# Attention and routed experts on one core: a new opening, another order on GpSimd, bfloat16 ranks, and exponent scores from 32 rows of keys

## The chip, the cores and the metric

One core of one Trainium2 chip runs the whole kernel. The metric is the device time of one execution in microseconds, from three runs; lower is better.

## The reference

The input is 16 batches (B) of 128 tokens (S) with 256 features (H), and a context of 128 rows of 64 features for each batch. Two steps follow one another, each with a residual.

```python
x = x + xattn(layernorm(x), ctx, ctx)   # 32 query heads of 8 features, 8 key/value heads; softmax over 128 keys
x = x + ffn(layernorm(x))               # router of 32 experts, top 4 by softmax, weights renormalised
# expert: h = silu(x @ gate.T) * (x @ up.T); y = h @ down.T   (256 -> 96 -> 256)
```

The context is both keys and values and is not projected. Four query heads share one key head.

## The kernel before, in words

**Stages.** The program has an attention and routing stage (the first 208 us of the span) and an expert stage (the rest). The first goes through the batches as a software pipeline: `pipeline` calls `turn(b)` of every engine for b = -3 to 18, and in one turn each engine works for several batches at once (for the maxima of batch b+1, the exponentials of b, the routing of b-2 and b-3). Each turn has eight steps u. The order inside a turn is written out by hand for each engine, and semaphores tie the engines together.

**Attention of a batch.** Keys lie as columns, in groups of 32 rows for each of four heads (QUAD): 24 rows hold a high and a low part of the eight features, one row carries the row maximum, the rest is zero. `kdiag` holds them block by block on the diagonal (head j in rows 32j to 32j+31), so that one matmul with 128 rows gives the scores of four heads. TensorE (PE in the profile) makes two kinds of scores. `scores_for_max` (L532) has the queries as weights and gives scores with keys along the free side; VectorE (DVE) takes the maximum over keys (`take_max`, L771) straight into the query rows. `queries_for_exp` (L507) transposes the queries again, now with the maximum in them. `scores_for_exp` (L542) has one head's block of `kdiag` as weights (128 rows, of which 32 are not zero) and the queries as moving data, and ScalarE (ACT) takes the exponential from PSUM (`exponentials`, L1102). There are two PSUM banks for either kind. `sum_values` (L555) multiplies by values and a column of ones, four heads in four column strips of 32; ScalarE copies the sums (L1108), TensorE transposes them back (L564), VectorE divides (L776, L787), and GpSimd (POOL) adds to x (L342).

**Routing of a batch.** VectorE and GpSimd make the second norm (L797 to L818, the seed of the square root by `seed_norm2`, L1240, on GpSimd); TensorE transposes (L573) and makes the logits (L579); VectorE takes the top four and a one-hot matrix `hot` in bfloat16 (`choose`, L832 to L843). `route_rank` (L587, L588) counts how many choices of each expert come before this one: four matmuls with `reached` and, with one row, a matmul in float32 of a row of ones with `hist`, the counts of the batches before. VectorE turns that into slot numbers (`places`, L859, L864), ScalarE keeps the counts (`keep_counts`, L1143), and GpSimd scatters the normalised rows to DRAM by four indirect DMAs (`scatter_rows`, L1251), after `name_rows` (L1262) has put the tokens' numbers behind them.

**Opening.** The sync engine (SP) loads keys, x, the constants and the context in a fixed order (L392 to L415). VectorE rounds the keys of the first four batches (`high_keys`, L718), GpSimd makes the remainder (`low_keys`, L1217), VectorE joins them (`join_parts`, L724), and SP copies each batch's keys to `kdiag` by four DMAs (`diagonal`, L374). The first norm is made for four batches together (`norm1`, L739 to L759, its seed on GpSimd in `seed_norm1`, L1223). TensorE fills its waiting time with 16 matmuls of an identity (`keep_busy`, L594). The norms of the third and the fourth group are made in turns 0 and 3 (`NORMS_AT`).

**GpSimd's turn.** It runs in this order: `low_part` of batch b+2 (L1231), the seed of a norm in turns 0 and 3, the third and the fourth scatter of b-4, `name_rows` of b-3, `low_keys` in turns 0 to 2, the first scatter of b-3, `add` of b-1, the second scatter of b-3, `seed_norm2` of b-1.

**Experts.** 95 pages of 128 rows are loaded, transposed (L660), multiplied (L666 to L687) and scattered back (L1300); VectorE adds four results to each token (`combine`, L1036), for the last batch from four DMAs that SP issues one after the other (L476).

Of the kernel before, what the change touches and what calls it, by code (L numbers as in the profile page):

```python
# [158 lines left out]
def xattn_moe(nc, x, x_by_group, ctx_rows, ctx_k, const, router_t, gate_up, down, out):  # L159
    with ExitStack() as stack:  # L160
# [16 lines left out]
        reached = sb("reached", [P, P], BF16)  # L177
        x2 = sb("x2", [P, B, H])
# [35 lines left out]
        hist = sb("hist", [1, B + 1, E])  # L214
# [53 lines left out]
        krows_v = Steps(sem("krows_v"), "high low rows")  # L268
        kdiag_in = [sem(f"kdiag_in{r}") for r in range(UNROLL)]
# [18 lines left out]
        rank_done = sem("rank_done")  # L288
# [22 lines left out]
        zero, one, end = Idx(0, 0), Idx(0, 1), Idx(0, B - 1)  # L311
# [33 lines left out]
        def _(sp):  # L345
# [55 lines left out]
            sp.wait_ge(zeroed_v, 1)  # L401
            diagonal(Idx(0, 0))
# [62 lines left out]
            def load_results(b):  # L465
# [8 lines left out]
                if b.k == B - 1:  # L474
                    for k in range(TOP_K):
                        sp.dma_start(res[:, b.slot, k, :], res_v[b.k, :, k * H:(k + 1) * H]).then_inc(last_in[k], 16)  # L476
                    return
# [24 lines left out]
        def _(pe):  # L502
# [33 lines left out]
            def scores_for_exp(b, h):  # L536
# [45 lines left out]
            def route_rank(b):  # L582
                pe.wait_ge(choose_v.sem, choose_v.at("hot", b))
                if live(b.plus(-1)):
                    pe.wait_ge(hist_kept, b.times(1))
                for k in range(TOP_K):
# [37 lines left out]
            pe.wait_ge(zeroed_v, 5)  # L624
# [8 lines left out]
            nc.tensor.matmul(ps[:, 6, :], ones[0:1, :], hist[0:1, 1:B + 1, :].rearrange("p b e -> p (b e)"),  # L633
# [73 lines left out]
        def _(dve):  # L707
# [12 lines left out]
            def join_parts(c):  # L720

                raw = chunk_keys(c)
                dve.wait_ge(krows_v.sem, krows_v.at("low", Idx(0, c)))
                nc.vector.scalar_tensor_tensor(raw.bitcast(F32R), khigh[:, :].bitcast(F32), cst[:, C_SPLIT:C_SPLIT + 1], raw,  # L724
                                               ALU.mult, ALU.add).then_inc(krows_v.sem, 1)

# [93 lines left out]
            def choose(b, name):  # L820
# [16 lines left out]
                if name == "hot":  # L837
                    w("idx")
                    if live(b.plus(-2)):
                        alone(dve)  # L840
                        dve.wait_ge(place_v.sem, place_v.at("at", b.plus(-2)))
# [10 lines left out]
            def places(b, name):  # L852
# [8 lines left out]
                if name == "pos":  # L861
                    dve.wait_ge(place_v.sem, place_v.at("at", b))
                    with nc.allow_low_precision(reason="one term isn't zero, and it is a whole number"):
                        nc.vector.reduce_sum(pos[:, b.slot, :], at[:, :, :], AX).then_inc(place_v.sem, 1)  # L864

            def turn(b):

                b1, b2, b3 = b.plus(-1), b.plus(-2), b.plus(-3)
                for u in range(KVH):
# [20 lines left out]
                    if u == 2:  # L890
                        do(places, b3, "pos")
                    if u == 4:
# [16 lines left out]
            nc.vector.tensor_copy(hist[0:1, 0, :], cst[0:1, C_START:C_START + E]).then_inc(zeroed_v, 1)  # L909
            dve.wait_ge(zeroed_v, 6)  # L910
            for name in norm1_v.names:
                if name == "sq":
                    join_parts(0)
                norm1(0, name)
# [153 lines left out]
        def _(act):  # L1068
# [71 lines left out]
            def keep_counts(b):  # L1140

                act.wait_ge(place_v.sem, place_v.at("at", b))
                nc.scalar.copy(hist[0:1, b.plus(1).one(), :].rearrange("p o e -> p (o e)"), rank_ps[0:1, :]).then_inc(hist_kept, 1)  # L1143

            def turn(b):
                for u in range(KVH):
                    do(exponentials, b, u)
# [58 lines left out]

        @block.gpsimd
        def _(pool):
# [4 lines left out]
            def low_keys(c):  # L1213

                pool.wait_ge(krows_v.sem, krows_v.at("high", Idx(0, c)))
                raw = chunk_keys(c)
                nc.gpsimd.tensor_scalar(raw, raw, cst[:, C_SPLIT + 1:C_SPLIT + 2], cst[:, C_SPLIT + 2:C_SPLIT + 3],  # L1217
# [138 lines left out]
```

## Time and profile before

| what | us |
|---|---|
| median of 3 runs | 365.33 (363.32 to 365.61) |
| the profiled execution's own time | 367.11 |
| its span, first to last instruction | 365.3 |
| PE busy (share of the span) | 320.7 (88%) |
| DVE busy | 272.4 (75%) |
| ACT busy | 261.6 (72%) |
| POOL busy | 216.1 (59%) |

Busy times are sums over the span. The profiled execution is 1.8 us longer than its span and as much above the median of the runs. PE is the matmul side of TensorE, PEld its weight loads, which run beside matmuls where they can. A matmul's row in the timeline goes from its start to its modelled end, so that the rows of a stream overlap.

### The profile page before, as it was taken

Reading aid. Unit: us, or ns where it says so; the run is one execution under the profiler, and the core shown is the slowest. Engines: PE = TensorE matmul, PEld = TensorE weight load, DVE = VectorE, ACT = ScalarE, POOL = GpSimd, SP = SyncE. Lnnn points to the kernel's source line nnn. Section 1 sums busy time; section 2 is a strip of 40 time slices with the busy share of each in tenths; the row PEclk is TensorE's granted clock in tenths of the full one; section 3 lists DMA queues with packets and bytes.
Section 4 is the critical chain, followed back from the end, with each engine's and each line's share of the span. In section 5 each row is a group of like instructions: output and inputs, shape, how many; then the busy total and the mean of one; then the engine's idle time right before and its main releaser. Section 6 shows DMA issues by size and latency. Waiting matters only on the chain.

```text
span 365.3 us, 10044 instructions
## 1 busy us (share of the span) xinstructions
PE 320.7 (88%) x2109; PEld 247.4 (68%) x2110; DVE 272.4 (75%) x1050; ACT 261.6 (72%) x737; POOL 216.1 (59%) x269
## 2 busy tenths in 40 slices
PE   0798989699999999999988689999999988989950
PEld 0564555466666666666555578999998977979940
DVE  5679999578888888888564557776656967887874
ACT  1158888589999999998855546777777766767740
POOL 1524231756666766665676407777776666776770
PEclk9989999989999999999997889999999999999995
DMA  7769811122676699621222355656667778777643
GB/s 249 182 196 314 274 30 31 47 75 89 200 218 209 185 302 273 184 88 60 76 75 91 100 152 151 200 179 190 198 208 261 232 250 260 250 233 226 206 141 120
DMA packets 46214, 63.97 MB, mean 175 GB/s; under 512 B 9683, under 2 KB 36702, under 8 KB 46176
## 3 DMA queue, kind: packets, MB, share of 16 engines
q1 hardware_dynamic: 38544, 46.47, 43.2%
q0 software_dynamic: 7632, 17.07, 13.4%
q8 instruction: 15, 0.25, 0.3%
q14 instruction: 23, 0.19, 0.2%
HBM read 37.93 MB, written 27.53 MB: 179 GB/s over the span
## 4 chain that ended last, share of the span: by engine, by line
PE 63%; issue 12%; DVE 8%; POOL 8%; DMA 6%; ACT 2%; POOLq 1%; SPq 0%; DVEq 0%; ACTq 0%
PE ps L666 14%; PE ps L532 8%; PE ps L555 6%; PE ps L542 6%; PE ps L660 5%; PE ps L507 4%; POOL slots L1251 4%; PE ps L687 3%; PE ps L564 3%; PE ps L684 3%; PE ps L672 3%; PE ps L685 3%; DMA results<-probs,dest 2%; DMA cst<-const 2%; DVE qrow L771 2%
## 5 line engine op out<-in xcount | busy, mean ns | idle before, releaser
L1300 POOL DMA_INDIRECT results<-probs,dest x95 | 100.6, 1059 | 49.7 <-issue 26.2
L771 DVE TENSOR_REDUCE qrow<-ps 128x4 fp32r<-128x512 f32 x128 | 87.1, 685 | 17.9 <-PE ps L532 17.1
L1251 POOL DMA_INDIRECT slots<-slotrow,pos x64 | 64.7, 1011 | 36.5 <-issue 21.5
L1102 ACT ACTIVATE probs<-ps 128x512 f32<-128x512 f32 x128 | 74.8, 598 | 9.8 <-PE ps L542 8.7
L666 PE MATMUL ps<-guw,probs 128*128 (+1 forms) x380 | 78.1, 329 | 0.0
L532 PE MATMUL ps<-scoring 128*128 128x512 f32 x128 | 60.7, 474 | 5.6 <-DVE qrow L771 4.8
L666 PEld LDWEIGHTS ps<-guw,probs 128*128 128x128 f32 x380 | 59.9, 191 | 0.1
L542 PE MATMUL ps<-scoring 128*128 128x512 f32 x128 | 51.7, 406 | 0.1
L532 PEld LDWEIGHTS ps<-scoring 128*128 128x128 f32 x128 | 24.6, 193 | 37.0 <-DVE qrow L771 24.8
L1018 DVE TENSOR_TENSOR probs<-probs,ps 128x96 f32<-128x96 f32 x95 | 24.1, 253 | 31.1 <-ACT probs L1183 28.2
L1189 ACT COPY probs<-ps 128x256 f32<-128x256 f32 x95 | 35.4, 373 | 13.8 <-PE ps L687 8.6
L1199 ACT COPY probs<-ps 128x256 f32<-128x256 f32 x95 | 35.9, 378 | 5.8 <-PE ps L660 5.8
L660 PE MATMUL ps<-cst,krows 128*128 128x128 f32 x190 | 37.0, 276 | 3.0 <-DMA krows<-slots 3.0
L1183 ACT ACTIVATE probs<-ps 128x96 f32<-128x96 f32 x95 | 23.9, 251 | 20.7 <-PE ps L666 16.2
L507 PEld LDWEIGHTS ps<-identr,qrow 128*128 128x128 f32 x256 | 28.8, 145 | 11.0 <-issue 5.1
L684 PE MATMUL ps<-scoring,hidt 96*128 (+1 forms) x95 | 34.8, 366 | 1.4 <-ACT hidt L1195 1.3
L555 PE MATMUL ps<-probs,vals 128*9 128x512 f32 x256 | 33.5, 595 | 0.2 <-ACT probs L1102 0.2
L1036 DVE SCALAR_TENSOR_TENSOR x<-qrow,wt,x 128x256 f32 (+1 forms) x64 | 30.8, 484 | 3.3 <-DMA qrow<-results 1.8
L507 PE MATMUL ps<-identr,qrow 128*128 128x128 f32 x256 | 30.0, 243 | 3.3 <-POOL vals L1236 2.1
L594 PE MATMUL ps<-identr 128*128 128x512 f32 x67 | 24.7, 508 | 9.1 <-DVE reached L908 9.1
L672 PE MATMUL ps<-cst,probs 128*96 128x128 f32 x95 | 26.1, 274 | 4.2 <-DVE probs L1018 4.2
L687 PE MATMUL ps<-scoring,hidt 96*128 (+1 forms) x95 | 28.9, 304 | 0.8 <-DVE hidt L1025 0.6
(119 smaller groups left out, 619.1 us busy)
## 6 DMA issues: line engine op xcount, KB each, us to landing
krows<-slots SPq DMA_DIRECT2D x95, 132.0 KB
qrow<-results SPq DMA_DIRECT2D x15, 512.0 KB, 4.1
guw<-gate_up SPq DMA_DIRECT2D x16, 384.0 KB
slots<-cst SPq DMA_DIRECT2D x4, 1056.0 KB, 9.9
dw<-down SPq DMA_DIRECT2D x8, 384.0 KB
krows<-ctx_k SPq DMA_DIRECT2D x4, 512.0 KB, 4.7
x<-x_in_dram SPq DMA_DIRECT2D x4, 512.0 KB, 5.0
xn<-x_by_group SPq DMA_DIRECT2D x16, 128.0 KB, 2.9
```

The source lines that it names most:

```text
L507: last = nc.tensor.transpose(qt_ps[q][:, g * S:(g + 1) * S].bitcast(F32R), src, identr[:, :])
L532: nc.tensor.matmul(max_ps[u % 2], qtmax[:, b.k % 2, q, g, :], kdiag[:, b.slot, q, :, :].rearrange("p j t -> p (j t)"), start=True, stop=Tr ...
L542: nc.tensor.matmul(exp_ps[h % 2], kdiag[:, b.slot, q, j, :], qtexp[:, b.k % 2, q, :, :].rearrange("p g s -> p (g s)"), start=True, stop=Tr ...
L555: last = nc.tensor.matmul(pv_ps[32 * j:32 * j + VC, :], vals[:, b.slot, h, :], probs[:, h, :], start=True, stop=True)
L660: last = nc.tensor.transpose(pxt_ps[t.k % 2][:, c * P:(c + 1) * P], page[:, t.slot, c * P:(c + 1) * P], ident)
L666: last = nc.tensor.matmul(gu_ps[t.k % 2], pxt[:, t.k % 2, c, :], tile_of(guw[:, c, :, :], expert[t.k]), start=c == 0, stop=c == CH - 1)
L684: nc.tensor.matmul(y_ps[t.k % 2], hidt[:, t.k % 2, 0, :], high, start=True, stop=False)
L687: nc.tensor.matmul(y_ps[t.k % 2], hidt[:, t.k % 2, 1, :], high, start=False, stop=True).then_inc(y_done, 1)
L771: nc.vector.reduce_max(qrow[:, b.slot, q, g, :, 3, 0], max_ps[u % 2].rearrange("p (j t) -> p j t", t=S), AX).then_inc(max_taken, 1)
L1102: nc.scalar.activation(probs[:, h, :], exp_ps[h % 2], ACT.Exp, scale=SCALE).then_inc(exp_taken, 1)
L1251: nc.gpsimd.indirect_dma_start(slots, bass.IndirectOffsetOnAxis(pos[:, b.slot, k:k + 1], 0), slotrow[:, b.slot, :], None).then_inc(scatter ...
L1300: nc.gpsimd.indirect_dma_start(results, bass.IndirectOffsetOnAxis(dest[:, t.slot:t.slot + 1], 0), yout[:, t.slot, :], None, bounds_check=N ...
```

## The change

Four edits go together.

1. **Scores for the exponentials.** Each matmul of `scores_for_exp` takes only the 32 rows of keys and queries that belong to its head. Two heads are issued one behind the other at even steps u, on TensorE and, for the exponentials, on ScalarE.
2. **Ranks.** The counts before a batch come from `sofar`, a bfloat16 running sum of `hot` that VectorE keeps (`count`), by four matmuls with a matrix of ones, and a fifth adds the start of each expert's region. The one-row float32 matmul is gone.
3. **Opening.** VectorE makes the first norm up to its seed before it waits for the constants. It writes the first batch's `kdiag` itself, by four instructions of 32 rows, in place of four DMAs. GpSimd makes the norm's seed ahead of `low_keys`, which is cut in two.
4. **GpSimd's order, and the end.** The seed of a norm goes behind `add`; `name_rows` goes to the end of the turn, one batch earlier; the seed of the second norm group goes from turn -3 to turn -2. ScalarE issues the last two of the four loads of the last results.

```diff
@@ SP
-            sp.wait_ge(zeroed_v, 1)
-            diagonal(Idx(0, 0))
@@ PE scores_for_exp
-                nc.tensor.matmul(exp_ps[h % 2], kdiag[:, b.slot, q, j, :],
-                                 qtexp[:, b.k % 2, q, :, :].rearrange("p g s -> p (g s)"),
+                rows = slice(32 * j, 32 * j + 32)
+                nc.tensor.matmul(exp_ps[h % 2], kdiag[rows, b.slot, q, j, :],
+                                 qtexp[rows, b.k % 2, q, :, :].rearrange("p g s -> p (g s)"),
@@ PE route_rank
+                    pe.wait_ge(counted, b.times(1))
...
-                nc.tensor.matmul(rank_ps, ones[0:1, :], hist[0:1, b.one(), :].rearrange("p o e -> p (o e)"),
-                                 start=False, stop=True).then_inc(rank_done, 1)
+                for k in range(TOP_K):
+                    nc.tensor.matmul(rank_ps, every[:, :], sofar[:, k, :], start=False, stop=False)
+                nc.tensor.matmul(rank_ps, every[:, :], regions[:, :], start=False, stop=True).then_inc(rank_done, 1)
@@ PE turn
-                    do(scores_for_exp, b, u)
+                    if u % 2 == 0:
+                        do(scores_for_exp, b, u)
+                        do(scores_for_exp, b, u + 1)
...
-            pe.wait_ge(zeroed_v, 5)
+            pe.wait_ge(zeroed_v, 4)
@@ DVE
+            def first_diagonal():
+                dve.wait_ge(first_low, 1)
+                dve.wait_ge(zeroed_v, 1)
+                for j in range(QUAD):
+                    rows = slice(32 * j, 32 * j + 32)
+                    high = khigh[rows, 0:NQ * S].bitcast(F32).rearrange("p (q t) -> p q t", q=NQ)
+                    nc.vector.scalar_tensor_tensor(kdiag[rows, 0, :, j, :], high, cst[rows, C_SPLIT:C_SPLIT + 1], krows[rows, 0, :, :],
+                                                   ALU.mult, ALU.add).then_inc(kdiag_in[0], 16)
+            def count(b):
+                dve.wait_ge(rank_done, b.times(1, 1))
...
+                nc.vector.tensor_tensor(sofar[:, :, :], sofar[:, :, :], hot[:, b.k % 2, :, :], ALU.add).then_inc(counted, 1)
@@ DVE opening
             high_keys(0)
+            for name in norm1_v.names[:-4]:
+                norm1(0, name)
             dve.wait_ge(const_in, 16)
             nc.vector.tensor_copy(identr[:, :], ident).then_inc(zeroed_v, 1)
+            for name in norm1_v.names[-4:]:
+                norm1(0, name)
+            first_diagonal()
+            join_parts(0)
             nc.vector.tensor_copy(reached[:, :], cst[:, C_REACHED:C_REACHED + P]).then_inc(zeroed_v, 1)
...
@@ ACT turn
-                    do(exponentials, b, u)
+                    if u % 2 == 0:
+                        do(exponentials, b, u)
+                        do(exponentials, b, u + 1)
@@ POOL turn
-                if b.k in NORMS_AT:
-                    seed_norm1(NORMS_AT[b.k])
-                if b.k == -3:
+                if b.k == -2:
                     seed_norm1(1)
...
-                do(name_rows, b.plus(-3))
...
                 if b.k < B:
                     do(add, b.plus(-1))
+                if b.k in NORMS_AT:
+                    seed_norm1(NORMS_AT[b.k])
                 do(scatter_rows, b.plus(-3), 1)
                 do(seed_norm2, b.plus(-1))
+                if b.k < B:
+                    do(name_rows, b.plus(-2))
...
@@ POOL opening
             pool.wait_ge(zeroed_p, 3)
+            seed_norm1(0)
             pool.wait_ge(const_in, 16)
             low_keys(0)
-            seed_norm1(0)
```

## Rows read from the trace of the kernel before

**Rows 1.** Windows: stretch, length, busy us (instructions) by engine, granted clock, DMA.

```profile
core 0: us, PE busy (x) PEld busy (x) DVE busy (x) ACT busy (x) POOL busy (x), PEclk, DMA share, GB/s
54.00:64.00 10.00, 9.49 (x61) 5.46 (x61) 9.73 (x33) 8.53 (x21) 1.52 (x4) 1.00 0.11 29
84.00:174.00 90.00, 90.00 (x635) 59.64 (x635) 75.77 (x235) 83.84 (x197) 59.16 (x91) 1.00 0.59 181
129.38:138.95 9.57, 9.57 (x71) 6.46 (x70) 8.05 (x25) 9.02 (x22) 6.45 (x11) 1.00 1.01 290
```

**Rows 2.** Chain of waits: start, length, what; first value sums of turns 5 and 15.

```profile
81.47 0.98 PE ps L555 x8
...
176.72 0.97 PE ps L555 x8
```

**Rows 3.** Timeline of TensorE in turn 10: start, length (us), engine, line, operation.

```profile
129.81 0.61 PE L555 MATMUL ps<-probs,vals 128*9 128x512 f32 x4
...
131.22 0.27 PE L587 MATMUL ps<-hot,reached 128*128 128x32 bf16 x4
131.41 0.41 PE L588 MATMUL ps<-hist,cst 1*128 x2
131.75 0.50 PE L532 MATMUL ps<-scoring 128*128 128x512 f32 x1
132.08 0.39 PE L542 MATMUL ps<-scoring 128*128 128x512 f32 x1
132.31 0.39 PE L532 MATMUL ps<-scoring 128*128 128x512 f32 x1
```

**Rows 4.** Timeline of TensorE's weight loads (PEld) in the same stretch.

```profile
131.52 0.18 PEld L588 LDWEIGHTS ps<-hist,cst 1*128 1x128 f32 x1
...
131.85 0.19 PEld L542 LDWEIGHTS ps<-scoring 128*128 128x128 f32 x1
```

**Rows 5.** Timeline of TensorE in the opening; in brackets its idle time before, and the releaser.

```profile
9.15 6.67 PE L594 MATMUL ps<-identr 128*128 128x512 f32 x16 [9.15 <-DVE reached L908]
17.95 0.98 PE L507 MATMUL ps<-identr,qrow 128*128 128x128 f32 x8 [2.14 <-POOL vals L1236]
19.22 0.76 PE L532 MATMUL ps<-scoring 128*128 128x512 f32 x1 [0.29 <-ACT scoring L1092]
```

**Rows 6.** DMA issues by line: KB each, us from issue to landing.

```profile
ctx<-ctx_rows SPq DMA_DIRECT2D x1, 512.0 KB, 8.2
```

**Rows 7.** Timeline of turns 0, 3 and 4: GpSimd, VectorE and TensorE.

```profile
32.31 1.01 POOL L1223 TENSOR_TENSOR seed<-ve,neghalf 128x4 f32<-128x4 f32 x1 [7.42 <-DVE ve L745]
34.55 1.74 DVE L724 SCALAR_TENSOR_TENSOR krows<-guw,cst,krows 128x1024 fp32r<-128x1024 f32 x1
...
64.32 1.02 POOL L1223 TENSOR_TENSOR seed<-ve,neghalf 128x4 f32<-128x4 f32 x1 [6.79 <-DVE ve L745]
66.78 1.05 PE L555 MATMUL ps<-probs,vals 128*9 128x512 f32 x8
67.81 0.74 POOL L342 TENSOR_TENSOR x<-x,att 128x256 f32<-128x256 f32 x1
70.36 0.50 PE L532 MATMUL ps<-scoring 128*128 128x512 f32 x1 [2.54 <-DVE qrow L771]
73.83 0.63 PE L542 MATMUL ps<-scoring 128*128 128x512 f32 x1
```

**Rows 8.** Groups by line over the span: busy us, mean ns, idle before.

```profile
L843 DVE TENSOR_TENSOR hot<-topidx,cst 128x128 bf16<-128x128 uint32 x16 | 5.0, 316 | 2.3 <-DVE topidx L836 0.4
```

**Rows 9.** Chain of waits from 168 to 214 us: shares by line.

```profile
by line: POOL slots L1251 28.3%; issue 18.2%; PE ps L555 6.4%; DMA slots<-slotrow,pos 6.2%; PE ps L542 5.5%; DMA krows<-slots 5.2%; PE ps L532 5.0%; PE ps L666 4.4%; POOL seed L1240 2.5%; PE ps L660 2.0%; PE ps L507 1.9%; PE ps L564 1.9%; P
```

**Rows 10.** Timeline of GpSimd in turn 17.

```profile
194.29 0.98 POOL L1251 DMA_INDIRECT slots<-slotrow,pos  x1 [0.92 <-POOL slotrow L1262]
```

**Rows 11.** Timeline of the last results: their loads on SP's queue, their sums on VectorE.

```profile
357.44 1.75 SPq L476 DMA_DIRECT2D qrow<-results  x4
...
359.76 2.25 DVE L1036 SCALAR_TENSOR_TENSOR x<-qrow,wt,x 128x256 f32<-128x256 f32 x4 [1.13 <-DMA qrow<-results]
```

More of the change, by code:

```diff
@@ L268, in xattn_moe @@
         krows_v = Steps(sem("krows_v"), "high low rows")
+        first_low = sem("first_low")
         kdiag_in = [sem(f"kdiag_in{r}") for r in range(UNROLL)]
@@ L310, in xattn_moe @@
         block = stack.enter_context(nc.Block())
-        zero, one, end = Idx(0, 0), Idx(0, 1), Idx(0, B - 1)
+        zero, end = Idx(0, 0), Idx(0, B - 1)
         def attention(eng, turn):
@@ L474, in load_results @@
                 if b.k == B - 1:
-                    for k in range(TOP_K):
+                    for k in range(TOP_K // 2):
                         sp.dma_start(res[:, b.slot, k, :], res_v[b.k, :, k * H:(k + 1) * H]).then_inc(last_in[k], 16)
@@ L632, in _ @@
             pe.wait_ge(sums_copied, NQ * B)
-            nc.tensor.matmul(ps[:, 6, :], ones[0:1, :], hist[0:1, 1:B + 1, :].rearrange("p b e -> p (b e)"),
+            nc.tensor.matmul(ps[:, 6, :], ones[0:1, :], hist[0:1, :, :].rearrange("p b e -> p (b e)"),
                              start=True, stop=True).then_inc(hist_t, 1)
@@ L840, in choose @@
                         alone(dve)
-                        dve.wait_ge(place_v.sem, place_v.at("at", b.plus(-2)))
+                        dve.wait_ge(counted, b.times(1, -1))
                     sel = topidx[:, b.k % 2, 0:TOP_K].unsqueeze(2).broadcast_to([P, TOP_K, E])
@@ L864, in places @@
                         nc.vector.reduce_sum(pos[:, b.slot, :], at[:, :, :], AX).then_inc(place_v.sem, 1)
+            def count(b):
+                dve.wait_ge(rank_done, b.times(1, 1))
+                if live(b.plus(-1)):
+                    alone(dve)
+                    dve.wait_ge(counted, b.times(1))
+                nc.vector.tensor_tensor(sofar[:, :, :], sofar[:, :, :], hot[:, b.k % 2, :, :], ALU.add).then_inc(counted, 1)
             def turn(b):
@@ L891, in turn @@
                         do(places, b3, "pos")
+                        do(count, b3)
                     if u == 4:
@@ L1205, in _ @@
             experts(act, expert_turn)
+            for k in range(PAGES - RING, PAGES):
+                t = Idx(0, k, RING)
+                act.wait_ge(y_out[t.slot], t.turns(16, 16))
+                alone(act)
+            act.wait_ge(summed, TOP_K * (B - UNROLL))
+            alone(act)
+            last = results.rearrange("(b s k) h -> b s (k h)", s=S, k=TOP_K)[B - 1]
+            for k in range(TOP_K // 2, TOP_K):
+                act.dma_start(res[:, end.slot, k, :], last[:, k * H:(k + 1) * H]).then_inc(last_in[k], 16)
         @block.gpsimd
@@ L1215, in low_keys @@
                 pool.wait_ge(krows_v.sem, krows_v.at("high", Idx(0, c)))
-                raw = chunk_keys(c)
-                nc.gpsimd.tensor_scalar(raw, raw, cst[:, C_SPLIT + 1:C_SPLIT + 2], cst[:, C_SPLIT + 2:C_SPLIT + 3],
-                                        ALU.mult, ALU.add).then_inc(krows_v.sem, 1)
+                for raw, done in ((chunk_keys(0)[:, 0:NQ * S], first_low), (chunk_keys(0)[:, NQ * S:], krows_v.sem)) if c == 0 else (
+                        (chunk_keys(c), krows_v.sem),):
+                    nc.gpsimd.tensor_scalar(raw, raw, cst[:, C_SPLIT + 1:C_SPLIT + 2], cst[:, C_SPLIT + 2:C_SPLIT + 3],
+                                            ALU.mult, ALU.add).then_inc(done, 1)
             def seed_norm1(c):
```

31 lines of the change are left out of this document (19 added, 12 removed).

## Prediction

> **What bounds the kernel now.** I read the windows by stage first. From 84 to 174 us TensorE is busy in all 90.00 us; ScalarE is next with 83.84 and VectorE has 75.77 [rows 1]. The chain of waits says the same: in this stretch it holds TensorE alone, and the first value sums of turns 5 and 15 stand 176.72 - 81.47 = 95.25 us apart, 9.53 for each of ten turns [rows 2]. A turn taken by itself has ScalarE at 9.02 of 9.57 [rows 1]: time saved on TensorE is worth some 0.4 us a turn and no more, while time added there counts in full. Earlier another engine leads: from 54 to 64 us VectorE is busy for 9.73 of 10 us and TensorE waits now and then [rows 1]. Third, the timeline of the two places where TensorE stands idle: the opening, whose first transpose starts at 17.95 [rows 5], and turn 4 [rows 7]. After some 180 us the chain follows GpSimd's scatters, one behind the other [rows 9], and from 208 us the experts, which the change leaves alone up to the last loads.
>
> **Exponent scores.** What decides is the price of going from matmuls of 128 rows to matmuls of 32 rows and back. The trace has a relative: the one-row matmul of the ranks, L588. In an undisturbed stream matmuls of 512 columns start 0.23 apart (132.08, 132.31), and the load for the next one runs beside the one before: L542's load starts at 131.85, while L532 lasts until 132.25 [rows 3, 4]. Around L588 it does not. L587 ends at 131.49 and L588 starts at 131.41; L588 ends at 131.82 and the next L532 at 131.75 starts together with its load [rows 3]. So each change of shape waits for the end of the work before it, less 0.07 us. A score row lasts 0.39 instead of the pitch of 0.23; its successor can start 0.39 - 0.07 = 0.32 after it, and its own load, no longer hidden, adds 0.10 (131.75 to 132.08 is 0.33, not 0.23). That is 0.42 - 0.23 = 0.19 for a change, 0.38 for the two around a pair.
>
> Against that the two heads of a pair lie in different rows and banks and may run side by side, as the four value sums in four column strips do: four matmuls of some 0.6 us each fit into 0.61 [rows 3]. The second head still needs its own load. Two such loads of L588 follow 0.11 apart (131.41, 131.52) [rows 3, 4]. So the second starts 0.11 behind the first instead of 0.23 and gains 0.12. A pair costs 0.38 - 0.12 = +0.26. Bounds: if the loads also go side by side, the gain is 0.22 and the pair costs +0.16; if the two heads run one after the other, +0.38. I take +0.26, as L588's loads are the nearest row. Four pairs make +1.04 a turn.
>
> **Ranks.** From the start of L587 to the working start of the next scores (131.75 + 0.10) are 0.63 us [rows 3]. Nine bfloat16 matmuls in its place follow 0.03 apart (four in 0.27, of which 0.18 is one), so 0.27, and some 0.06 for the next load: 0.33. This saves 0.30, and bounds are 0.20 to 0.36. VectorE gets one `count` a batch, between 0 (it hides) and the 0.32 of L843, a larger operation on 128 columns [rows 8]. It falls into VectorE's 1.5 us of slack in a full turn [rows 1] and waits for a rank that is already there; the next one-hot matrix but one waits for it five steps later.
>
> TensorE's turn therefore grows by 1.04 - 0.30 = 0.74, to 10.27 (bounds 0.28 to 1.32). ScalarE's 9.02 fit into it, and its copies only move one exponential later. I count eleven such turns, 4 to 14: +8.1. In turns 0 to 3 VectorE covers part of it; TensorE has some half a microsecond free there [rows 1], so I take 0.4 of 0.74 each, +1.6 (0 to 3).
>
> **Opening.** Now GpSimd's first norm stands behind the constants and the low keys, and the first transpose waits for GpSimd until 17.95 [rows 5]. Afterwards VectorE's norm starts some 3 us earlier, behind the keys, and the four DMAs for the first diagonal leave SP's queue, so the three later diagonals, the query rows and x chunks behind them start earlier too. What is late next are the 16 filling matmuls, which TensorE takes in order: 9.15 + 6.67 = 15.8 [rows 5], 0.1 less because they no longer wait for L908. The context lands at 4.54 + 8.2 = 12.7 [rows 6], with GpSimd's low part behind it at 13.6, still under cover. VectorE's four diagonals, at 0.3 to 0.5 each, and the rest of the join end before 13.5, under the same cover; without it they would cost their 1.2 to 2 us. So the transposes start 2.2 earlier. The first score matmul now has a row of 0.76 in place of 0.39 [rows 3, 5]: it ran at 1.2 GHz, after TensorE had stood idle for 2.14 us. Without this gap I expect 2.4 GHz and 0.7 more. Together -2.9 (bounds -1 to -3.6).
>
> **GpSimd's order.** In turn 0 GpSimd waits 7.42 us for VectorE before a seed, with `low_keys` queued behind it, and VectorE's join, waiting for those, takes 1.74 beside them [rows 7]. With the low keys first I take -1.0 (0 to -2). In turn 3 the same seed waits until 64.32, `add` starts at 67.81 behind it and a scatter, VectorE's second norm and maxima wait for `add`, and TensorE stands idle 2.54 us, to 70.36; its scores then take 0.63 at 1.2 GHz [rows 7]. From the value sum at 66.78 to that of turn 5 at 81.47 are 14.7 us for one turn, 5.2 over the usual 9.5 [rows 2, 7]. With the seed behind `add`, its sums are there before 64 us, so I let 4.1 of the 5.2 go (bounds -2 to -5). What is late next is TensorE itself. In the closing turns 16 to 18 each `name_rows` stands in a gap of 0.92 before a scatter [rows 10]; some of that goes, -0.3 (0 to -1).
>
> **The end.** Four loads are issued within 1.75 us, and their sums follow each other in 2.25 [rows 11]; each load is there before its sum is due, so issuing two from ScalarE gains nothing. Cover gone, it is 0.4 either way.
>
> **Sum.** -2.9 - 1.0 - 4.1 - 0.3 + 8.1 + 1.6 = +1.4. The profiled execution took 367.1 (its span of 365.3 and 1.8 around it), so 368.5 for it; from the median of the runs, 365.3, the forecast is **366.7**, no measurable change. By the bounds of the pair alone it is 361.4 to 373.0: eleven turns by four pairs by 0.10 or 0.12, and some 1 in the early turns.
>
> The Trainium skill, "TensorE: Matmul & The Clock Gate", section "The mechanism" of Part 3, has a tile's weights load beside the matmuls of other row groups and gives a pack of tiles as one matmul and some 4 ns for each further tile. No row here has two row strips side by side; the loads of L588, in one strip, follow 0.11 apart. By that rule the sum would be the lower bound, 361.4.
>
> **Rivals.**
> 1. *The loads of the two heads overlap.* A pair costs +0.16, the turn grows by 0.34, so eleven turns add 3.7, the early ones 0.7: -8.3 + 4.4 = -3.9, **361.4**. For it: the loads of the four strips of L555 fit into the same 0.61; against it, those have 9 columns, not 128. This is the case of the page named above.
> 2. *No price for the shape, or the slices do not make one.* If 32 rows run in the stream like 128, TensorE saves the 0.30 of the ranks at least, and ScalarE's 9.02 and its waits set a turn of about 9.2: eleven times -0.33 is -3.6, and with -8.3 it is **353.4**. Against it: both sides of L588 [rows 3]; for it: that one has a single row and float32.
> 3. *The two heads run one after the other* (the other side). The second head waits for the first, with two changes of shape still to pay: +0.38 a pair, 1.22 a turn. Eleven turns add 13.4 and the early ones 2.6: -8.3 + 16.0 = +7.7, **373.0**. It decides as soon as a turn grows by more than 0.63, where eleven turns and the early ones pass the gains of 8.3. For it: no row has row strips side by side.
> 4. *The early gains are half eaten*, as turns 0 to 4 are bound by VectorE, with the count and the first diagonals added there: -4.2 instead of -8.3, **370.8**.
>
> **How the numbers follow.** Chances: forecast 0.38, rival 1 0.20, rival 2 0.12, rival 3 0.17, rival 4 0.13. A measurement of this kernel tells about 1% from no change, so faster is below 361.7 and slower above 369.0. Faster: rival 2 and over half of rival 1, 0.24. Slower: rival 3, most of rival 4 and some of the forecast's upper side, 0.32. Between: 0.44. The range is **357 to 374.5**; it leaves out rival 2 and the far end of rival 3. The likeliest case alone has 363 to 370.
>
> **What would show it.** In the profile after: pitch of the value sums in turns 5 to 14 (10.3; 9.9, 9.2 and 10.7 are rivals 1, 2 and 3); the starts of the two L542 of a pair (0.11 apart; near 0 and 0.23 for rivals 1 and 3); a gap of some 0.4 before and behind a pair; the first transposes at 15.7; no idle TensorE over 1 us in turns 3 and 4 and scores of 0.39 throughout. The forecast is wrong if the turn is under 9.8 or over 10.7, or if the first value sum of turn 4 comes later than 66.

## The result and the profile after

The changed kernel takes 362.92 us (median of 20 runs, 360.28 to 367.12), the kernel before 367.1 in 20 runs (363.32 to 368.94). The ratio is 0.9892, 95% interval 0.9861 to 0.9924: 1.1% faster, some 4 us. The forecast was 366.7 and no measurable change. Its range holds the measured time, its direction is wrong, and the time is near that of the first rival, 361.4. The forecast started from 365.3, the median of three runs; as changes, +1.4 was forecast and -4.2 measured. Of rows_only below, two of four executions, the profiled one among them, were slow (380.09 and 382.26 against 374.0): its ratio is that of the other two, and of its profile only the turns are read, at a granted clock of 1.00.

Where the time went shows best in the two profiled executions (spans 365.3 and 359.4), cut at events that both have: the first of the eight value sums (L555 before, L558 after) at step 0 of turns 1, 5 and 15, and the first page transpose of the experts (L660, L669). Starts in us from the span's start; the last column is made of the prediction's own terms.

| stretch | before | after | difference | predicted |
|---|---|---|---|---|
| start to turn 1 | 34.84 | 33.15 | -1.7 | -2.9 - 1.0 + 0.4 = -3.5 |
| turn 1 to turn 5 | 46.56 | 43.30 | -3.3 | -4.1 + 1.2 + 0.7 = -2.2 |
| turn 5 to turn 15 (ten turns) | 95.25 | 99.07 | +3.8 | +7.4 |
| turn 15 to the first page transpose | 33.07 | 29.98 | -3.1 | -0.3 |
| from there to the end | 155.56 | 153.91 | -1.6 | 0 |
| span | 365.28 | 359.41 | -5.9 | +1.4 |

**The steady turns.** First the windows of the profile after: stretch, length, busy us (instructions) by engine, granted clock, DMA.

```profile
core 0: us, PE busy (x) PEld busy (x) DVE busy (x) ACT busy (x) POOL busy (x), PEclk, DMA share, GB/s
84.00:174.00 90.00, 89.79 (x642) 49.59 (x640) 74.07 (x237) 81.16 (x187) 57.10 (x88) 1.00 0.57 177
136.20:146.10 9.90, 9.90 (x76) 5.49 (x79) 8.17 (x27) 9.16 (x23) 6.46 (x11) 1.00 0.59 187
```

TensorE still bounds the turns, as in [rows 1], but a turn takes 9.90 and not the 10.27 of the sum. Next the chain of waits (start, length, what; a step of TensorE's runs from the end of the matmuls before to its own end): the value sums of turns 5 and 15, which answer to [rows 2], and one turn with its four pairs, L545 x2.

```profile
76.52 0.98 PE ps L558 x8
...
138.18 0.32 PE ps L534
138.51 0.43 PE ps L545 x2
138.94 0.43 PE ps L534
...
140.44 0.43 PE ps L545 x2
140.87 0.37 PE ps L576 x2
...
142.89 0.43 PE ps L545 x2
143.32 0.47 PE ps L509 x4
...
145.11 0.43 PE ps L545 x2
145.54 0.58 PE ps L567 x4
...
175.59 0.98 PE ps L558 x8
```

99.07 us for ten turns are 9.91 a turn, +0.38 over the 9.53 of before. Each pair holds the chain for 0.43, less than two heads at the pitch of 0.23, and the step behind it is longer than elsewhere. TensorE's timeline (start, length, engine, line, operation) shows the places of [rows 3] and [rows 5]: the opening, the value sums of turn 4 (at 65.16, before the 66 of the prediction's last test), the ranks and one pair.

```profile
9.32 5.76 PE L601 MATMUL ps<-identr 128*128 128x512 f32 x16 [9.32 <-DVE identr L938]
14.93 0.84 PE L509 MATMUL ps<-identr,qrow 128*128 128x128 f32 x8
16.20 0.47 PE L534 MATMUL ps<-scoring 128*128 128x512 f32 x1 [0.43 <-ACT scoring L1125]
...
18.50 0.51 PE L534 MATMUL ps<-scoring 128*128 128x512 f32 x1 [1.14 <-DVE qrow L791]
...
65.16 1.04 PE L558 MATMUL ps<-probs,vals 128*9 128x512 f32 x8
...
137.79 0.26 PE L593 MATMUL ps<-hot,reached 128*128 128x32 bf16 x4
137.91 0.25 PE L595 MATMUL ps<-sofar,every 128*128 128x32 bf16 x4
138.01 0.18 PE L596 MATMUL ps<-regions,every 128*128 128x32 bf16 x1
138.03 0.47 PE L534 MATMUL ps<-scoring 128*128 128x512 f32 x1
138.44 0.50 PE L545 MATMUL ps<-scoring 32*128 32x512 f32 x2
138.87 0.50 PE L534 MATMUL ps<-scoring 128*128 128x512 f32 x1
```

The weight loads beside them, which answer to [rows 4]:

```profile
138.01 0.19 PEld L534 LDWEIGHTS ps<-scoring 128*128 128x128 f32 x1
138.43 0.18 PEld L545 LDWEIGHTS ps<-scoring 32*128 32x128 f32 x2 [0.24 <-issue]
138.87 0.19 PEld L534 LDWEIGHTS ps<-scoring 128*128 128x128 f32 x1 [0.25 <-issue]
```

The two heads of a pair are one row each: two loads in 0.18, the length of one, and two matmuls in 0.50. Their starts are 0.003 apart. On both sides the waits are there, as foreseen: the pair starts 0.41 after the scores ahead of it (138.03 to 138.44), and the next matmul 0.43 after the pair (to 138.87), together with its own load; 0.42 was worked out for each. The nine matmuls of the ranks take 0.24 from start to the next scores (137.79 to 138.03).

**Opening and turn 4.** The transposes start at 14.93 instead of 17.95 [rows 5], the filling matmuls run through in 5.76 instead of 6.67, and the first scores take 0.47 in place of 0.76 (but see the last section on both). But the next scores but one stand 1.14 for a maximum. VectorE's timeline says why:

```profile
15.96 1.41 DVE L759 BATCH_NORM_STATS2 bn<-x 128x6 f32<-128x256 f32 x4
...
17.76 2.57 DVE L791 TENSOR_REDUCE qrow<-ps 128x4 fp32r<-128x512 f32 x4
```

The statistics of the second four blocks hold VectorE until 17.76. GpSimd's timeline answers to [rows 7] and [rows 10]: `add` (L346), then the seed without any wait, and in the closing turns the two copies of `name_rows` (L1308) for later turns and a scatter that follows 0.17 behind, without the gap of 0.92.

```profile
61.79 0.73 POOL L346 TENSOR_TENSOR x<-x,att 128x256 f32<-128x256 f32 x1 [0.21 <-DVE att L807]
62.63 1.05 POOL L1269 TENSOR_TENSOR seed<-ve,neghalf 128x4 f32<-128x4 f32 x1
...
188.49 0.31 POOL L1308 COPY slotrow<-cst 128x4 f32<-128x4 f32 x2
188.97 1.05 POOL L1297 DMA_INDIRECT slots<-slotrow,pos  x1 [0.17 <-issue]
```

**The end.** The timeline of SP's and ScalarE's queues and of VectorE, against [rows 11]:

```profile
351.93 0.80 SPq L478 DMA_DIRECT2D qrow<-results  x2
352.02 0.87 ACTq L1250 DMA_DIRECT2D qrow<-results  x2
...
355.22 1.66 DVE L1069 SCALAR_TENSOR_TENSOR x<-qrow,wt,x 128x256 f32<-128x256 f32 x3 [0.42 <-DMA qrow<-results]
```

All loads are issued by 352.9, 0.96 after the first, in place of 1.75. The last sum ends 4.95 after the first issue (356.88 - 351.93), before 4.57 (362.01 - 357.44). Nothing is gained there.

### The profile page after: what moved, and what is told of

The parts are those of the page before. It is cut to its first block, busy times and chain, and to the rows that moved or that the text cites. A ratio compares the mean times of both kernels' runs of the same rounds, so it can differ in the third digit from the quotient of the medians.

```text
span 359.4 us, 10176 instructions
## 1 busy us (share of the span) xinstructions
PE 318.0 (88%) x2157; PEld 229.0 (64%) x2158; DVE 276.4 (77%) x1072; ACT 262.3 (73%) x737; POOL 213.8 (59%) x270
## 4 chain that ended last, share of the span: by engine, by line
PE 56%; DMA 11%; DVE 11%; issue 10%; POOL 7%; ACT 2%; POOLq 1%; DVEq 0%; SPq 0%; ACTq 0%
PE ps L675 11%; PE ps L534 9%; DMA results<-probs,dest 8%; PE ps L558 7%; PE ps L545 5%; PE ps L509 4%; PE ps L669 4%; POOL slots L1297 4%; DVE qrow L791 3%; PE ps L567 3%; PE ps L696 3%; PE ps L693 2%; PE ps L681 2%; PE ps L694 2%; DMA x<-x_in_dram 2%
## 5 line engine op out<-in xcount | busy, mean ns | idle before, releaser
L1297 POOL DMA_INDIRECT slots<-slotrow,pos x64 | 63.7, 995 | 44.3 <-issue 23.6
L1135 ACT ACTIVATE probs<-ps 128x512 f32<-128x512 f32 x128 | 69.3, 593 | 7.4 <-PE ps L545 6.1
L534 PE MATMUL ps<-scoring 128*128 128x512 f32 x128 | 58.4, 474 | 3.5 <-DVE qrow L791 2.8
L534 PEld LDWEIGHTS ps<-scoring 128*128 128x128 f32 x128 | 22.9, 187 | 36.4 <-DVE qrow L791 19.8
L669 PE MATMUL ps<-cst,krows 128*128 128x128 f32 x190 | 36.4, 272 | 3.0 <-DMA krows<-slots 3.0
L545 PE MATMUL ps<-scoring 32*128 32x512 f32 x128 | 32.7, 494 | 1.1 <-ACT scoring L1129 1.0
L558 PE MATMUL ps<-probs,vals 128*9 128x512 f32 x256 | 33.5, 595 | 0.2 <-ACT probs L1135 0.2
L509 PEld LDWEIGHTS ps<-identr,qrow 128*128 128x128 f32 x256 | 27.4, 144 | 9.6 <-issue 6.9
L509 PE MATMUL ps<-identr,qrow 128*128 128x128 f32 x256 | 31.0, 246 | 1.7 <-DVE att L807 1.5
L601 PE MATMUL ps<-identr 128*128 128x512 f32 x67 | 21.5, 453 | 9.3 <-DVE identr L938 9.3
```

The costliest lines, as they stand in the source:

```text
L509: last = nc.tensor.transpose(qt_ps[q][:, g * S:(g + 1) * S].bitcast(F32R), src, identr[:, :])
L534: nc.tensor.matmul(max_ps[u % 2], qtmax[:, b.k % 2, q, g, :], kdiag[:, b.slot, q, :, :].rearrange("p j t -> p (j t)"), start=True, stop=Tr ...
L545: nc.tensor.matmul(exp_ps[h % 2], kdiag[rows, b.slot, q, j, :], qtexp[rows, b.k % 2, q, :, :].rearrange("p g s -> p (g s)"), start=True, s ...
L558: last = nc.tensor.matmul(pv_ps[32 * j:32 * j + VC, :], vals[:, b.slot, h, :], probs[:, h, :], start=True, stop=True)
L669: last = nc.tensor.transpose(pxt_ps[t.k % 2][:, c * P:(c + 1) * P], page[:, t.slot, c * P:(c + 1) * P], ident)
L1135: nc.scalar.activation(probs[:, h, :], exp_ps[h % 2], ACT.Exp, scale=SCALE).then_inc(exp_taken, 1)
```

## The experiments

Ten kernels were run, in three groups; ratios are to the kernel before in runs of the same group. "Pitch" is the mean turn from the value sums of turn 5 to those of turn 15 in the profiled execution.

| kernel | ratio to before [95%] | span | turn 1 | turn 5 | pitch | turn 15 to first page |
|---|---|---|---|---|---|---|
| before | 1 | 365.3 | 34.84 | 81.40 | 9.52 | 33.07 |
| after | 0.9892 [0.9861, 0.9924] | 359.4 | 33.15 | 76.45 | 9.91 | 29.98 |
| u128_alt | 0.9754 [0.9697, 0.981] | 358.3 | 32.64 | 75.33 | 9.49 | 31.88 |
| rows_only | 1.0191 [1.0125, 1.0258] | 378.3 | 35.85 | 85.24 | 10.13 | 35.04 |
| single32 | one run | 388.8 | 33.70 | 80.73 | 11.84 | 35.02 |
| same_strip | one run | 371.6 | 33.58 | 79.78 | 10.64 | 31.18 |
| pair128 | 0.975 [0.9665, 0.9836] | 357.1 | 32.93 | 75.66 | 9.69 | 30.02 |
| names_only | 0.9911 [0.9871, 0.995] | 360.2 | 34.76 | 79.33 | 9.53 | 31.92 |
| seed_only | 0.9873 [0.9775, 0.9972] | 359.5 | 35.21 | 77.37 | 9.52 | 32.68 |
| old_ranks | one run | 367.1 | 36.07 | 80.08 | 10.12 | 31.30 |
| late_stats | 0.9771 [0.9724, 0.9818] | 356.2 | 32.84 | 75.62 | 9.49 | 31.18 |
| pair_late_stats | 0.9826 [0.9783, 0.9868] | 356.8 | 33.10 | 75.85 | 9.69 | 30.62 |

**1. The changed kernel without its scores edit (u128_alt).**

```diff
-                rows = slice(32 * j, 32 * j + 32)
+                rows = slice(0, P)
...
-                    if u % 2 == 0:
-                        do(scores_for_exp, b, u)
-                        do(scores_for_exp, b, u + 1)
+                    do(scores_for_exp, b, u)
```

(and the same for `exponentials` on ScalarE.)

> The changed kernel with the scores edit undone: 128 rows, one head at each step; opening, GpSimd order and ranks stay. Theory (a pair of 32-row heads costs 0.16 us over two 128-row heads, as both changes of shape are paid and the two heads run wholly side by side): the pitch of the value sums falls from 9.91 to about 9.3 (9.53 less 0.30 of the ranks, with ScalarE's 9.0 close behind), so ten to eleven turns give back some 6 us: 0.973 of the kernel before. Rival (the 32-row pairs are a gain and the slower turn comes from elsewhere, such as the order of ScalarE or the count on VectorE): the pitch stays at 9.9 or rises to 10.2, and the time stays at 0.989 or goes above it.

Measured: 357.78 us, ratio 0.9754, pitch 9.49. So everything but the scores edit is worth some 9 us, and the scores edit costs 0.9892 - 0.9754 = 0.0138 of 367, or 5.1 us by the medians (the profiled executions, of which that of u128_alt was its longest, lie only 1.1 apart). Its turn is 9.91 - 9.49 = +0.42, or 0.10 a pair. The pitch is almost that of before (9.52), though the ranks have shrunk: in this order they, with whatever else the change does in a turn, are worth 0.03.

**2. The scores edit alone, in the kernel before (rows_only).** The inverse of the diff above.

> The kernel before with the scores edit alone (32 rows, two heads at a time). Theory: pitch 9.53 + 4 x 0.16 = 10.2 and turns 0 to 4 longer by 0.3 to 0.6 each, so some 7 to 9 us slower: 1.022 of the kernel before. Rival (the edit gains): pitch at or below 9.53, ratio at or below 1.00.

Measured: ratio 1.0191, pitch 10.13, +0.60 over before: 0.15 for each of four pairs. The edit is a loss by itself, as the prediction had it, and its price is close to the lower bound of +0.16 and not +0.26.

**3. 32 rows, one head at a step (single32).** The changed kernel, with the order of the heads of experiment 1 and the 32 rows kept.

> The changed kernel with 32 rows, but one head at each step as before, so that no two strips stand side by side. Theory (each head pays two changes of shape, 0.38 us, with nothing to set against it): pitch 9.53 - 0.30 + 8 x 0.38 = 12.3, less where a change is shared with the value sums: 12.0 to 12.3. Rival (a change of shape costs little, and that is why a pair costs 0.16): pitch 10.0 to 10.5.

Measured: pitch 11.84, so (11.84 - 9.49) / 8 = 0.29 for a lone head. That is the price of two changes of shape with nothing to set against it, a little under the 0.38 that was worked out for the two around a pair. TensorE's timeline there has the head 0.43 behind the scores and the next matmul 0.42 behind the head, each against 0.23 in an undisturbed stream [rows 3]: 0.39 on the spot.

```profile
141.60 0.50 PE L534 MATMUL ps<-scoring 128*128 128x512 f32 x1
142.03 0.49 PE L545 MATMUL ps<-scoring 32*128 32x512 f32 x1
142.45 0.53 PE L509 MATMUL ps<-identr,qrow 128*128 128x128 f32 x4
```

One head of 32 rows occupies 0.42 to 0.43 here, as two do in the changed kernel: the second head of a pair is free.

**4. Both heads of a pair in one row strip (same_strip).** Both read the rows of the pair's first head, so the scores of the odd heads are left out.

```diff
-                rows = slice(32 * j, 32 * j + 32)
+                rows = slice(64 * (j // 2), 64 * (j // 2) + 32)
```

> The changed kernel with both heads of a pair read from the same 32 rows (the rows of the first of them), so the second head's scores are those of other rows; number, shape and order of the matmuls stay. Theory (the two run side by side because they lie in different row strips): the second starts some 0.22 us behind the first, not 0.003, and the pitch grows by 4 x 0.22 to 10.8. Rival (32-row matmuls are short or overlap whatever the rows): starts and pitch stay, 9.9.

Measured: pitch 10.64, (10.64 - 9.91) / 4 = 0.18 more a pair. TensorE's timeline of a pair, its second head by itself, and then the loads:

```profile
140.21 0.73 PE L545 MATMUL ps<-scoring 32*128 32x512 f32 x2
...
140.54 0.39 PE L545 MATMUL ps<-scoring 32*128 32x512 f32 x1
```

```profile
140.21 0.29 PEld L545 LDWEIGHTS ps<-scoring 32*128 32x128 f32 x2 [0.24 <-issue]
```

In one strip the two loads take 0.29, so the second is 0.29 - 0.18 = 0.11 behind the first, as in the pair of L588 [rows 3, 4]. The second matmul starts 140.54 - 140.21 = 0.33 behind the first, and the two take 0.73 - 0.50 = 0.23 longer than one. In two strips all three differences vanish. This is the row that the prediction took for the pair, and the reason why it did not hold. Nor would it have held in one strip: 0.11 lies between the loads, 0.33 between the matmuls.

**5. 128 rows, two heads at a time (pair128).** Only the `rows` line of experiment 1.

> The changed kernel, with the scores for the exponentials reading all 128 rows again, but still for two heads at steps 0 and 2. This parts the number of rows from the order of the work. Theory A (the price is the change between shapes of matmul, 0.40 us for a pair beside scores for the maxima that begin 0.43 behind it): a pair then costs 2 x 0.214 on PE, as two single heads do, and the turn takes 9.4 to 9.6 us against 9.91 in the changed kernel, so the time is that of the version with 128 rows and single heads (its turn 9.49): 356 to 360, ratio 0.97 to 0.985. Rival B (the price is the order: ScalarE is given two heads at once and then none, or the matmuls wait for the exponentials of the head before): the turn stays at 9.8 to 10.0 and the ratio is 0.988 to 0.995.

Measured: 357.54 us, ratio 0.975, pitch 9.69. The time is theory A's, the turn neither's: it lies between, 0.20 over single heads and 0.22 under the changed kernel. The chain of waits of one turn, pairs and what follows each:

```profile
136.36 0.45 PE ps L545 x2
136.81 0.23 PE ps L534
...
138.29 0.47 PE ps L545 x2
138.76 0.22 PE ps L576 x2
...
140.61 0.47 PE ps L545 x2
141.08 0.29 PE ps L509 x4
...
142.69 0.66 PE ps L545 x2
143.35 0.44 PE ps L567 x4
```

The four pairs take 2.05 here and 4 x 0.43 = 1.72 in the changed kernel; what stands behind them takes 0.23 + 0.22 + 0.29 + 0.44 = 1.18 here and 0.43 + 0.37 + 0.47 + 0.58 = 1.85 there. So 32 rows save 0.33 in the steps of the pairs (0.20 of it in the last, whose 0.66 begins with a wait) and cost 0.67, or 0.17 a pair, in the steps behind. As a step also holds the wait ahead of it, TensorE's starts are the plainer measure: in an undisturbed stream of 128 rows, scores, two heads and the next scores take 3 x 0.23 = 0.69 from start to start [rows 3], with a pair of 32 rows 0.41 + 0.43 = 0.84. That is +0.15 a pair, paid on both sides of it, as in experiment 2. The order alone lengthens the turn by 0.20, but whether it costs whole time is not settled: pair128 and u128_alt, from different groups, have the same ratio, while pair_late_stats is 1.95 us over late_stats in one group.

**6. The old ranks in the changed kernel (old_ranks).**

```diff
-                for k in range(TOP_K):
-                    nc.tensor.matmul(rank_ps, every[:, :], sofar[:, k, :], start=False, stop=False)
-                nc.tensor.matmul(rank_ps, every[:, :], regions[:, :], start=False, stop=True).then_inc(rank_done, 1)
+                nc.tensor.matmul(rank_ps, ones[0:1, :], hist[0:1, b.one(), :].rearrange("p o e -> p (o e)"),
+                                 start=False, stop=True).then_inc(rank_done, 1)
```

(and `count` with its buffers taken out.)

> The changed kernel, with the ranks as before: one float32 matmul with a single row of weights and the running histogram, in place of the four counts and the regions in bfloat16 on 128 rows. Theory A (the single-row matmul is another shape too and drains the array at both sides; 0.20 to 0.36 us): the turn takes 10.10 to 10.25 us against 9.91, the span 361.5 to 364. Rival B (with pairs PE waits elsewhere, so that the ranks are hidden, as in the version with 128 rows where 9.49 stands beside 9.52): 9.88 to 9.98, span 359 to 361.

Measured: pitch 10.12 against 9.91: the new ranks are worth 0.21 a turn. That is theory A for the turn; the span is 3 over it. Turn 1 begins 2.9 late in this execution (36.07), and there the granted clock was 0.50: from turn 0's first value sums at 28.86 to those of turn 1 TensorE is busy in all 7.21 us, with scores of 0.80, where the changed kernel takes 33.15 - 28.58 = 4.57 at a granted clock of 1.00. Why is open: TensorE stood idle 0.70 ahead of 27.11 there, and the changed kernel, which stands idle 1.14 ahead of 18.50, keeps its clock. The chain of waits shows 0.33 + 0.43 for L590 and the scores behind it, where the changed kernel has 0.10 + 0.03 + 0.32 for the new matmuls and theirs (L595, L596, L534): 0.31 less on the spot, of which 0.21 is left over the whole turn.

```profile
132.79 0.33 PE ps L590 x2
133.12 0.43 PE ps L531
```

**7. GpSimd's order, one move at a time (names_only, seed_only),** in the kernel before.

```diff
-                do(name_rows, b.plus(-3))
...
                 do(seed_norm2, b.plus(-1))
+                if b.k < B:
+                    do(name_rows, b.plus(-2))
                 if b.k == B:
+                    name_rows(b.plus(-2))
+                    name_rows(b.plus(-1))
```

> The kernel before, with one edit alone: name_rows for a block is issued by POOL at the end of a turn, one turn earlier, instead of just ahead of the scatters that need its row numbers. Theory: only the closing turns gain, where one scatter in each of three turns waited 0.8 us for them; from the value sums of turn 15 to the last scatter 25.3 to 25.6 us against 27.86, pitch of turns 5 to 14 unchanged (9.5), so 2.3 us less in all: ratio 0.991 to 0.996. Rival (my prediction's size): 0.3 us, at most 1.0, ratio 0.997 to 1.0, because the scatters' wait moves to another row of POOL.

```diff
-                if b.k in NORMS_AT:
-                    seed_norm1(NORMS_AT[b.k])
...
                     do(add, b.plus(-1))
+                if b.k in NORMS_AT:
+                    seed_norm1(NORMS_AT[b.k])
```

> The kernel before, with one edit alone: the first step of the second normalisation's seed, in turns 0, 4 and 8 or where it stands in the list of turns, is issued by POOL behind the add in place of ahead of it. Theory: the stalls at turns 0 and 4 of 2 to 2.5 us each before the scores go (the value sums of turn 5 come at 77 to 79 us from the start against 81.40), the half clock behind them goes too, and the time falls by 2.5 to 4.5 us: ratio 0.988 to 0.993. Rival: another wait is late next (DVE's normalisation or the page of queries), and the value sums of turn 5 still come at 80.5 or later: ratio 0.997 to 1.0.

Measured: 0.9911 and 0.9873. seed_only does what was expected, with a ratio a little below the 0.988 to 0.993: value sums of turn 5 at 77.37, 4.0 earlier, and the half clock of turn 4 gone (0.50 from 73.1 to 76.4 before, 1.00 here throughout 62 to 77). names_only has the expected ratio, but not by the expected way: the first page comes 1.15 sooner after turn 15, not 2.3, and the last scatter starts 27.07 after turn 15's value sums in place of 27.86. Its other gain is at turn 4, 81.40 to 79.33. GpSimd's timeline:

```profile
64.37 1.02 POOL L1223 TENSOR_TENSOR seed<-ve,neghalf 128x4 f32<-128x4 f32 x1 [6.79 <-DVE ve L745]
65.58 1.22 POOL L1251 DMA_INDIRECT slots<-slotrow,pos  x1 [0.19 <-issue]
66.83 0.75 POOL L342 TENSOR_TENSOR x<-x,att 128x256 f32<-128x256 f32 x1
```

The seed still waits 6.79 us, but the scatter follows it by 0.19, not behind `name_rows` and a wait for it, and `add` starts at 66.83 instead of 67.81 [rows 7]. One microsecond on GpSimd there gave 2.1 at turn 5. TensorE's stall shrinks by as much, from 2.54 to 1.51, and about 0.9 more is clock: from the scores behind the ranks to the next value sums TensorE takes 4.68 before (72.57 to 77.25), at a granted clock of 0.64, and 3.82 in names_only (71.37 to 75.19), at 1.00. The two moves overlap: from the value sums of turn 4 to those of turn 5 are 14.62 before, 12.50 with names_only, 11.00 with seed_only and 11.29 with both, in the changed kernel.

**8. The statistics out of the first maxima's way (late_stats, pair_late_stats).** In u128_alt and pair128, the statistics of the second four blocks are taken between the first block's maxima.

```diff
-            for name in norm1_v.names[:-4]:
-                norm1(1, name)
             attention(dve, turn)
...
-                    if b.k == -1 and u >= UNROLL:
-                        norm1(1, norm1_v.names[u - KVH])
+                    if b.k == -1:
+                        for name in ((), norm1_v.names[0:2], norm1_v.names[2:4], norm1_v.names[4:8], norm1_v.names[8:9], (),
+                                     norm1_v.names[9:11], norm1_v.names[11:13])[u]:
+                            norm1(1, name)
```

(and GpSimd's `seed_norm1(1)` a turn later.)

> The changed kernel with the scores for the exponentials as before (128 rows, one head at a step), and with the statistics of the second group of four blocks taken by VectorE between the first block's maxima in place of ahead of them, and their seed by GpSimd a turn later. Theory (VectorE is what is late next in the new opening: the first score is there at 16.5 us and its maximum waits to 17.8 for these statistics): the first maximum begins by 16.9 us, the value sums of turn 1 at 31.5 to 32.0 us from the start against 32.64 without this edit, and the time is 0.6 to 1.1 us less: 356.6 to 357.3, ratio 0.972 to 0.975. Rival (the statistics only move, and the first block's maxima are late by them one by one, or the queries of block 1 are late because GpSimd waits for the seed): value sums of turn 1 at 32.4 to 33.5, and the same time as without the edit or up to 1 us more.

> The same two edits of the opening, with 128 rows and two heads at a time. Theory: as there, value sums of turn 1 at 31.8 to 32.3 us against 32.93, time 356 to 357. The order of the heads makes no difference to the whole, though the turn is 0.2 us longer with pairs (9.69 against 9.49), as the closing turns give back 1.9 us: the two kernels of this call stay within 1 us of each other. Rival: a turn longer by 0.2 us is paid eleven times and the pairs are 1.5 to 2.2 us slower.

Measured: the rivals. The first maximum starts at 16.71, as wanted, and the value sums of turn 1 still come at 32.84, against 32.64 without the edit (33.10 against 32.93 with pairs). The time is 357.73, against 357.78 without the edit. With pairs it is 359.68, 1.95 over late_stats, the 1.5 to 2.2 of the second rival; the ratios of pairs with and without the edit, 0.9826 and 0.975, have intervals that overlap. VectorE's timeline of late_stats:

```profile
16.71 1.29 DVE L789 TENSOR_REDUCE qrow<-ps 128x4 fp32r<-128x512 f32 x2 [1.18 <-PE ps L534]
17.92 0.74 DVE L757 BATCH_NORM_STATS2 bn<-x 128x6 f32<-128x256 f32 x2
...
22.57 0.69 DVE L767 TENSOR_TENSOR t<-seed 128x4 f32<-128x4 f32 x1
```

VectorE goes from one row to the next; what is moved there only changes places, and L767 now takes 0.69, not 0.15, beside a GpSimd multiplication (22.50 to 23.24, just behind the seed); why was not tested. The block's last maximum ends at the same 24.0 to 24.1 as in the changed kernel. It was right that VectorE is late next in the opening, and wrong that one can get round it by order.

## Why the prediction was wrong

**The step that failed** is the one on the second head: "The second head still needs its own load. Two such loads of L588 follow 0.11 apart (131.41, 131.52) [rows 3, 4]. So the second starts 0.11 behind the first instead of 0.23 and gains 0.12." L588's loads lie in one strip of rows; the heads of a pair lie in two. In two strips the loads take as long together as one and the matmuls start 0.003 apart; the 0.11 between the loads comes back as soon as both heads use one strip, with 0.33 between the matmuls (experiment 4). So the term for a pair is +0.15 by experiment 2 and by the starts in experiment 5 (0.10 by experiment 1, where the single heads also wait in places), not +0.26: about the lower bound, the first rival's value. The Trainium skill, "TensorE: Matmul & The Clock Gate", section "The mechanism" of Part 3, has a tile's load overlap where the row groups differ, with some 4 ns for each further tile. The trace agrees: two loads in 0.18, and 0.003 between the matmuls. The prediction weighed this rule and kept to the nearest row, which was near in shape and unlike in the one respect that decided.

**Shape changes.** Right in kind and in size: 0.41 ahead of a pair and 0.43 behind it where 0.42 was worked out, and a lone head costs 0.39 on the spot (worked out: 0.38), 0.29 by the turn. The edit alone is a loss.

**Ranks.** -0.30 was forecast with a lower bound of 0.20. On the spot it is -0.31, over the turn -0.21 beside the pairs. In the order of before the turn is only 0.03 shorter, though there is less for TensorE to do: ScalarE has 9.02 of 9.50 in such a turn of u128_alt. The prediction left some 0.4 of room there; less was found.

**The turn** therefore grows by +0.38 in place of +0.74, which is 3.6 us over ten turns. The change was missed by 1.4 + 4.2 = 5.6 in the medians and by 7.2 in the profiled executions (368.5 forecast, 361.3 measured), so this step is half of it in the profiles. The prediction's own test of the turn (under 9.8 or over 10.7) did not show this; its list of pitches did, as 9.9 was rival 1's.

**The terms outside the steady turns** each missed by more than the sum shows, with both signs. The opening and turn 0 were to give 3.9 with 0.4 taken back, and gave 1.7. The transposes came 3.0 earlier, more than the 2.2 worked out, as the filling matmuls ended at 15.1 and not 15.7. What is late next is VectorE by experiment 8, not these matmuls, and the scores edit costs 0.5 there (turn 1 at 33.15 against 32.64 in u128_alt). The 1.0 for the seed of turn 0 was not there: seed_only reaches turn 1 no earlier (35.21 against 34.84) and gains 0.8 between turns 1 and 4 (31.94 to 31.16).

Turns 1 to 4 gave 3.3 where 2.2 were due. The one from turn 4 to turn 5 gave its due, 3.3 (14.62 to 11.29) for the 4.1 of the stall less 0.7 for the turn. The 1.2 that pairs were to cost in turns 1 to 3 is 0.6 (32.01 from turn 1 to turn 4, 31.38 in u128_alt), and the other edits give as much back (31.94 before).

`name_rows` was sized at -0.3, with a bound of -1: alone it gives 1.15 before the first page, and 2.1 more at turn 4, a place that the prediction had put down to the seed alone. Its gap of 0.92 [rows 10] stands ahead of a scatter three times in before's closing turns (187.76, 194.29, 200.19). The closing as a whole gave 3.1; 1.9 of that is seen only in kernels that have pairs (31.88 to 30.02 with 128 rows), and half a microsecond of it with late statistics (31.18 to 30.62). Why was not settled; fewer long scatters are part of it, since two of before's last four take 1.40 and 1.47 instead of some 0.96, one of the changed kernel's last four 1.32.

**The end** gained nothing, as forecast. The 1.6 us between the first page and the end aren't explained: no edit touches the experts before their last loads, and the twelve kernels have 153.4 to 156.7 there without order. So the nearness to the first rival's time is in part luck: it has +4.4 in its turns and -8.3 elsewhere, the profiles have +3.8 in ten turns and -9.7 elsewhere, with the 1.6 and the 1.9 that no term foresaw.

**What stays better than both.** Everything of the change but the scores edit: 357.78 us, 0.9754 of before [0.9697, 0.981], against 0.9892 [0.9861, 0.9924] with it.

## What to carry to other kernels

In this kernel, narrow row tiles between full matmuls pay for the change on both sides; two heads side by side pay 0.10 to 0.15 us a pair at 512 columns, one alone 0.29. Whether more heads at a time earn that back wasn't tried. When a price is taken from the nearest row of a trace, ask which property makes the price (here: the same row strip or another) and not only which row looks most alike. And a saving on the leading engine is worth what the next engine leaves: the same ranks gave 0.21 a turn in one order and at most 0.03 was seen in the other.

## What the runs showed of the hardware that was not expected

- Two weight loads into two row strips take 0.18 us together, as long as one, and their matmuls start 0.003 apart; into one strip the loads take 0.29, and the matmuls start 0.33 apart.
- A head of 32 rows alone takes 0.42 to 0.43 of the stream, and so does a pair: the second head is free, but the first has no lower price.
- The granted clock from 16 to 25 us was 0.81 before and is 1.00 after, where TensorE no longer stands idle 2.14 us ahead of its transposes; the first scores take 0.47 instead of 0.76. When the clock falls differs between executions: in rows_only and seed_only, which keep the old opening and its idle time, the first scores take 0.47 too, and the granted clock falls to 0.50 at 20.2, not at 18.5.
- The sixteen filling matmuls took 5.76 in place of 6.67. The first of them follow 0.43 apart, the last 0.23. The step comes after fourteen before (15.18) and after nine in the changed kernel (13.31), at 13.5 in rows_only and at 14.8 in names_only, which both keep the old opening: it goes with the execution and not with the edits. The granted clock stands at 1.00 in the profile of both, so the reason is open.
- One microsecond of delay on GpSimd at the stall of turn 4 stood for 2.1 us in the value sums of turn 5, some 0.9 of them through the granted clock (0.64 against 1.00, experiment 7).
